# Gram blocks as two 64-row matmuls, and the tower of a tile spread over three quarters

### Which function is being tuned?

```python
e = stack([tbl_f[ids[:, f]] for f in range(39)], axis=1)         # [2048, 39, 32]
def cin(h0, h, W):                                               # W: [39, F, 128]
    return einsum('bid,bjd,ijk->bkd', h0, h, W)
conv1 = cin(e, e, W1); hidden1, final1 = conv1[:, :64], conv1[:, 64:]
conv2 = cin(e, hidden1, W2)
z = sum(concatenate([final1, conv2], axis=1), axis=2)            # [2048, 192]
h = concatenate([z, dense_ctx], axis=1)                          # [2048, 208]
h = relu(h @ W_top1 + b_top1)                                    # 512 wide
h = relu(h @ W_top2 + b_top2)                                    # 256 wide
y = h @ W_top3
```

### Which lines change?

A Gram block of four samples was one matmul of 128 rows with 160 moving columns, of which each group of 32 rows has its own 40. Now it is two matmuls of 64 rows with 80 moving columns each, rows 0 to 63 into one aux bank and rows 64 to 127 into the other; `x_diag` is half as large, and half as much of it is zero. The eight blocks of a quarter come in two steps of four (before: 3, 3 and 2), after products 3 and 6 (before: two after product 3, one after 5); each step takes both banks, and ScalarE reads both with one set of four copies, two sets per quarter instead of three. The tower of a tile leaves the second quarter of the next tile: its z step comes in that quarter after product 2, top1 in the third after product 0, top2 and y in the fourth after products 0 and 2. VectorE turns hidden after product 1 of its list (before: 3), and ScalarE holds the first factor of the quarter after next ahead of the first Gram copy (before: behind it). The ids are reordered to match.

```diff
-GCOLS = 2 * GROUPS * HALF_F
-GRAM_BLOCKS = (3, 3, 2)
+SIDES = 2
+SGROUPS = GROUPS // SIDES
+GCOLS = 2 * SGROUPS * HALF_F
+GRAM_STEPS = 2
+GBLOCKS = QBLOCKS // GRAM_STEPS
...
-HIDDEN_TURN_AT = 3
-GRAM_AT = {3: (0, 1), 5: (2,)}
-TOP2_AT = 4
+HIDDEN_TURN_AT = 1
+TOWER_AT = {(1, 2): "z", (2, 0): "top1", (3, 0): "top2", (3, 2): "y"}
+GRAM_AT = {3: 0, 6: 1}
...
-def ends_tile(n):
-    return n // QUARTERS - 1 if n % QUARTERS == 1 and n > 1 else None
+def tower_step(n, c):
+    tile, q = divmod(n - QUARTERS, QUARTERS)
+    return (TOWER_AT.get((q, c)), tile) if tile >= 0 else (None, None)
...
-        x_diag = sb("x_diag", [128, BLOCKS, 2, GROUPS, HALF_F])
+        x_diag = sb("x_diag", [128, BLOCKS, SGROUPS, 2, HALF_F])
...
-        aux_ps = [pb(f"aux_ps{s}", [128, BANK]) for s in range(2)]
+        aux_both = pb("aux_ps", [128, SIDES, BANK])
+        aux_ps = [aux_both[:, s, :] for s in range(SIDES)]
...
-            def take_gram(n, b):
+            def take_gram(n, s):
...
+                act.wait_ge(aux_ready, AUX["gram", n, s])
+                q = n % QUARTERS
+                cols = slice((q * GRAM_STEPS + s) * GBLOCKS * GROUPS, (q * GRAM_STEPS + s + 1) * GBLOCKS * GROUPS)
+                view = aux_both[:, :, 0:GBLOCKS * GCOLS].rearrange("p r (x a f) -> p a f r x", a=2, f=HALF_F)
                 for to, rows in ((gram_h, 0), (gram_x, HID)):
                     for a in range(2):
...
+                        last = copy(to[HID * a:HID * (a + 1), :, cols].rearrange("p f (r x) -> p f r x", r=SIDES),
+                                    view[rows:rows + HID, a, :, :, :])
+                last.then_inc(aux_copied, SIDES)
...
                     spread_x(t, q // 2, (0, 1))
-                if r is not None:
-                    take_z(r)
-                    take_top1(r)
+                if t and q == 1:
+                    take_z(t - 1)
+                if t and q == 2:
+                    take_top1(t - 1)
+                if t and q == 3:
+                    take_top2(t - 1)
+                    take_y(t - 1)
+                if ahead + 1 < TOTAL:
+                    hold(ahead + 1, 0)
                 if n:
                     take_gram(n - 1, 0)
                 if ahead + 1 < TOTAL:
-                    hold(ahead + 1, 0)
+                    hold(ahead + 1, 1)
                 if n:
                     take_gram(n - 1, 1)
...
+                if AUX["gram", n, s] > SIDES:
+                    pe.wait_ge(aux_copied, AUX["gram", n, s] - SIDES)
+                for k in range(GBLOCKS):
+                    block = q * QBLOCKS + s * GBLOCKS + k
+                    for r in range(SIDES):
+                        rows = slice(r * SGROUPS * DIM, (r + 1) * SGROUPS * DIM)
+                        last = nc.tensor.matmul(aux_ps[r][:, k * GCOLS:(k + 1) * GCOLS], hx[t % 2][rows, block, :],
+                                                x_diag[rows, block, :, :, :].rearrange("p g a f -> p (g a f)"),
+                                                start=True, stop=True)
+                last.then_inc(aux_ready, SIDES)
...
                 for c in range(CHUNKS):
                     sum_products(n, c)
-                    if r is not None and c == 0:
+                    step, r = tower_step(n, c)
+                    if step == "z":
                         z_step(r)
...
+                    if n and c in GRAM_AT:
+                        gram(n - 1, GRAM_AT[c])
```

More of the change, by code:

```diff
@@ L84, in number_aux_uses @@
     for n in range(TOTAL):
-        r = ends_tile(n)
         for c in range(CHUNKS):
-            if r is not None and c == 0:
-                tower(r, "z")
-            if r is not None and c == 2:
-                tower(r, "top1")
+            step, r = tower_step(n, c)
+            if step:
+                tower(r, step)
             if n and c in GRAM_AT:
[L92 to L97, removed]
+                order.extend([None, ("gram", n - 1, GRAM_AT[c])])
+    for s in range(GRAM_STEPS):
+        order.extend([None, ("gram", TOTAL - 1, s)])
     for step in ("z", "top1", "top2", "y"):
@@ L103 @@
 AUX = number_aux_uses()
-LAST_GRAM = len(GRAM_BLOCKS) - 1
+LAST_GRAM = GRAM_STEPS - 1
 def dlrm_tower(nc, dense_t, ids, tables, w1_pairs, w1_mirrored, w1_final, w2_pairs,
@@ L284, in _ @@
             nc.vector.memset(hx[0][:, :, HID + FIELDS:2 * HID], 0.0).then_inc(cleared, 1)
-            nc.vector.memset(x_diag[:].rearrange("p l a g f -> p (l a g f)"), 0.0).then_inc(cleared, 1)
+            nc.vector.memset(x_diag[:].rearrange("p l g a f -> p (l g a f)"), 0.0).then_inc(cleared, 1)
             dve.wait_ge(consts, 16 * len(CONSTS))
@@ L299, in _ @@
                     turn_hidden(turned)
-                if n >= LEAD and ends_tile(n - LEAD) is not None:
-                    sum_z1(ends_tile(n - LEAD))
+                if n - LEAD > QUARTERS and (n - LEAD) % QUARTERS == 1:
+                    sum_z1((n - LEAD) // QUARTERS - 1)
             turn_hidden(TOTAL - 1)
@@ L330, in spread_x @@
                     rows = slice(DIM * g, DIM * (g + 1))
-                    last = copy(x_diag[rows, blocks, :, g, :],
+                    last = copy(x_diag[rows, blocks, g % SGROUPS, :, :],
                                 hx[t % 2][rows, blocks, HID:HID + PADDED].rearrange("p l (f a) -> p l a f", a=2))
@@ L338, in aux_bank @@
                 return aux_ps[(AUX[use] - 1) % 2]
-            def take_gram(n, b):
[L342 to L346, removed]
+            def take_gram(n, s):
[3 more added lines that the diff above has]
+                view = aux_both[:, :, 0:GBLOCKS * GCOLS].rearrange("p r (x a f) -> p a f r x", a=2, f=HALF_F)
                 for to, rows in ((gram_h, 0), (gram_x, HID)):
                     for a in range(2):
-                        last = copy(to[HID * a:HID * (a + 1), :, col:col + blocks * GROUPS]
-                                    .rearrange("p f (l g) -> p f l g", g=GROUPS), view[rows:rows + HID, a, :, :, :])
-                last.then_inc(aux_copied, 1)
+                        last = copy(to[HID * a:HID * (a + 1), :, cols].rearrange("p f (r x) -> p f r x", r=SIDES),
+                                    view[rows:rows + HID, a, :, :, :])
+                last.then_inc(aux_copied, SIDES)
             def take_z(r):
@@ L406, in _ @@
                 if ahead + 1 < TOTAL:
-                    hold(ahead + 1, 0)
+                    hold(ahead + 1, 1)
                 if n:
                     take_gram(n - 1, 1)
[L410 to L417, removed]
                 if q % 2 == 0:
                     spread_x(t, q // 2, (2, 3))
-            for b in range(len(GRAM_BLOCKS)):
-                take_gram(TOTAL - 1, b)
+            for s in range(GRAM_STEPS):
+                take_gram(TOTAL - 1, s)
             take_z(TILES - 1)
@@ L448, in sum_products, with gram @@
                 last.then_inc(summed, 1)
-            def gram(n, b):
+            def gram(n, s):
                 t, q = divmod(n, QUARTERS)
-                if b == 0:
+                if s == 0:
                     pe.wait_ge(hidden_turned, n + 1)
                     pe.wait_ge(spread, 2 * t + q // 2 + 1)
[L455 to L461, removed]
+                if AUX["gram", n, s] > SIDES:
[8 more added lines that the diff above has]
+                last.then_inc(aux_ready, SIDES)
             def z_step(r):
@@ L510, in _ @@
             for n in range(TOTAL):
-                r = ends_tile(n)
                 for c in range(CHUNKS):
                     sum_products(n, c)
-                    if r is not None and c == 0:
+                    step, r = tower_step(n, c)
+                    if step == "z":
                         z_step(r)
-                    if r is not None and c == 2:
+                    if step == "top1":
                         top1_step(r)
[L518 to L521, removed]
+                    if step == "top2":
                         top2_step(r)
-                    if r is not None and c == 6:
+                    if step == "y":
                         y_step(r)
-            for b in range(len(GRAM_BLOCKS)):
-                gram(TOTAL - 1, b)
+                    if n and c in GRAM_AT:
+                        gram(n - 1, GRAM_AT[c])
+            for s in range(GRAM_STEPS):
+                gram(TOTAL - 1, s)
             z_step(TILES - 1)
@@ L561, in lay_out @@
         "dense_t": np.asarray(inputs["dense_ctx"]).T,
-        "ids": np.asarray(inputs["ids"]).reshape(TILES, QUARTERS, QBLOCKS, GROUPS, FIELDS)
-        .transpose(0, 3, 2, 1, 4).reshape(BATCH, FIELDS),
+        "ids": np.asarray(inputs["ids"])
+        .reshape(TILES, QUARTERS, GRAM_STEPS, SIDES, GBLOCKS, SGROUPS, FIELDS)
+        .transpose(0, 3, 5, 2, 4, 1, 6).reshape(BATCH, FIELDS),
         "w1_pairs": pairs,
```

### What does the profiler show before the change?

The page is one execution under the profiler, slowest core; times in us unless marked ns, Lnnn a source line. Parts: engine busy times, 40 slices in busy tenths (PEclk is TensorE's granted clock), DMA queues, the critical chain, the costliest instruction groups (busy, mean ns, idle before and its releaser), DMA issues.

```text
span 958.9 us, 24603 instructions
## 1 busy us (share of the span) xinstructions
PE 788.9 (82%) x10048; PEld 552.6 (58%) x10048; DVE 605.2 (63%) x547; ACT 600.3 (63%) x1250; POOL 589.5 (61%) x628
## 2 busy tenths in 40 slices
PE   0025487989899998989899988999898999999996
PEld 0002355657575766666576756666574767676765
DVE  2026277585858586785849584867858495959630
ACT  0013166785858685876858574867757585868672
POOL 6777777777777777575776767576757757200000
PEclk9997788999999999999999999999999899999999
DMA  4368688888888888888888887888888888878400
GB/s 152 44 136 205 133 206 175 211 190 208 214 188 231 177 220 179 216 182 210 199 200 225 186 221 168 222 187 214 182 205 201 190 219 176 239 176 228 142 2 1
DMA packets 193140, 174.02 MB, mean 181 GB/s; under 512 B 146618, under 2 KB 157620, under 8 KB 192900
## 3 DMA queue, kind: packets, MB, share of 16 engines
q1 hardware_dynamic: 172516, 162.05, 68.7%
q0 software_dynamic: 19968, 10.26, 7.1%
q10 hardware_dynamic: 544, 0.14, 0.1%
HBM read 157.14 MB, written 15.21 MB: 180 GB/s over the span
## 4 chain that ended last, share of the span: by engine, by line
PE 42%; DMA 19%; SPq 12%; DVE 8%; ACT 8%; issue 7%; POOL 4%; ACTq 0%; DVEq 0%
DMA array<-x_fields 19%; PE hidden_ps L443 17%; PE aux_ps L458 9%; SPq L208 6%; PE aux_ps L473 6%; SPq L199 6%; PE aux_ps L468 4%; POOL x_rows L237 4%; DVE array L268 3%; DVE pairs L268 3%; PE aux_ps L495 2%; ACT held_ps L308 2%; ACT gram_h L308 2%; ACT gram_x L308 2%; PE aux_ps L485 1%
## 5 line engine op out<-in xcount | busy, mean ns | idle before, releaser
L237 POOL DMA_INDIRECT x_rows<-in_tbl,ids_sb x624 | 589.3, 944 | 234.0 <-issue 187.2
L268 DVE TENSOR_TENSOR array<-held_ps,array 117x1024 f32<-117x1024 f32 (+1 forms) x320 | 377.8, 1214 | 263.0 <-ACT held_ps L308 247.8
L443 PE MATMUL hidden_ps<-array,w_pair 117*32 117x256 f32 (+1 forms) x5120 | 331.6, 387 | 71.1 <-DVE array L268 71.1
L308 ACT ACTIVATE held_ps<-array 117x1024 f32<-117x1024 f32 x192 | 195.9, 1021 | 153.2 <-DMA array<-x_fields 136.4
L443 PEld LDWEIGHTS hidden_ps<-array,w_pair 117*32 117x32 f32 (+1 forms) x5120 | 156.9, 111 | 180.5 <-issue 88.0
L458 PE MATMUL aux_ps<-x_diag,hx 128*128 128x160 f32 x1024 | 178.0, 318 | 60.5 <-DVE hx L276 57.8
L458 PEld LDWEIGHTS aux_ps<-x_diag,hx 128*128 128x128 f32 x1024 | 146.6, 194 | 115.5 <-DVE hx L276 73.7
L308 ACT ACTIVATE gram_h<-aux_ps 64x240 f32<-64x240 f32 (+1 forms) x384 | 131.0, 341 | 55.1 <-PE aux_ps L458 49.7
L268 DVE TENSOR_TENSOR pairs<-held_ps,array 117x1024 f32<-117x1024 f32 x128 | 155.2, 1213 | 8.3 <-DMA array<-x_fields 7.9
L443 PE MATMUL hidden_ps<-pairs,w_pair 117*32 117x256 f32 x2048 | 142.9, 387 | 0.9 <-DVE pairs L268 0.9
L308 ACT ACTIVATE gram_x<-aux_ps 64x240 f32<-64x240 f32 (+1 forms) x384 | 132.4, 345 | 4.5
(11 more groups left out here) (20 smaller groups left out, 162.9 us busy)
## 6 DMA issues: line engine op xcount, KB each, us to landing
array<-x_fields SPq DMA_DIRECT2D x896, 156.0 KB
x_rows<-in_tbl,ids_sb POOLq DMA_INDIRECT x624
x_fields<-x_rows SPq DMA_DIRECT2D x64, 104.0 KB
x_fields<-x_rows SPq DMA_DIRECT2D x64, 76.0 KB
x_fields<-x_rows SPq DMA_DIRECT2D x64, 52.0 KB
w_second<-in_w_pairs SPq DMA_DIRECT2D x1, 1280.0 KB
w_final<-in_w_final SPq DMA_DIRECT2D x1, 640.0 KB
wt<-in_w_top SPq DMA_DIRECT2D x1, 512.0 KB
```

The source lines that it names most:

```text
L237: pool.indirect_dma_start(out=x_rows[p][:, f * DIM:(f + 1) * DIM], out_offset=None, in_=tables[f], in_offset=bass.IndirectOffsetOnAxis(ap= ...
L268: nc.vector.tensor_tensor(bufs[into][0:rows, :], factor[0:rows, :], bufs[sbuf_m][0:rows, :], ALU.mult).then_inc(products, 1)
L308: return nc.scalar.activation(out, in_, ACT.Copy)
L443: last = nc.tensor.matmul(hidden_ps[n % 2][KTILE * g:KTILE * (g + 1), h * half:(h + 1) * half], w_pair[0:rows, c, h * KTILE:(h + 1) * KTIL ...
```

### How fast was the old version?

| what | value |
|---|---|
| time, median of 3 runs | 968.28 us (961.53 to 971.58) |
| time of the profiled execution | 960.74 us |
| span of the profiled execution | 958.9 us |
| TensorE matmul busy | 788.9 us (82%) |
| VectorE busy | 605.2 us (63%) |
| ScalarE busy | 600.3 us (63%) |
| GpSimd busy | 589.5 us (61%) |
| moved by DMA | 174.02 MB, mean 181 GB/s |

### What was predicted before the run?

TensorE was taken to bound the steady stretch until DMA binds; Gram blocks and two waits gave about 6.7 us per tile, counted as 5.2, so 968 less 78 is 890 us, 8 times in 10 between 862 and 930.

### Faster or slower?

Slower: a run takes 4.5% more time than it did.

| | before | changed |
|---|---|---|
| time, median | 967.51 us (961.53 to 971.58, 4 runs) | 1011.0 us (1002.92 to 1012.7, 4 runs) |
| ratio to before | | 1.0446, 95% interval 1.0375 to 1.0516 |
| span of the profiled execution | 958.9 us | 1001.1 us |
| mean granted clock of TensorE | 0.964 | 0.906 |

A forecast was written before the change was run, and what follows sets the result against it.

The forecast's parts named there:

- TensorE bounds the steady stretch: Steady stretch: TensorE, busy 50.43 of 54 us, sets the time, so removing its work saves time until DMA binds.
- DMA as a floor of 45.5 us per tile: Array loads: a tile's 10.9 MB need 45.5 us at some 239 GB/s, the rate at full share.
- The waits as gains: TensorE's list: z step's wait for Gram copies goes, 2.2 us per tile; half of 2.2 for hidden's turn goes too.
- The Gram term: Gram blocks: overlapping 64-row halves cut a block from about 0.305 to an estimated 0.20 us, 3.4 us per tile.
- all terms together: Gram blocks and both waits: about 6.7 us per tile, counted as 5.2 with DMA, 78 us for 15 tiles.
- strongest way to the other side: Gram blocks take 0.4 us without overlap, copy waits return: 968 plus 48, about 1,016 us; chance of slower 0.05.

### Why was the prediction wrong?

The prediction was 890 us, faster by 8%; measured were 1011.0 us, slower by 4.5%.

**The main cause of the measured outcome: the copies that free TensorE's banks stand in ScalarE's list behind holds (its copies of a factor into PSUM) that wait for array loads.** The change puts the hold of factor 0 of the quarter after next ahead of the first Gram copy, and lets the second Gram step need both banks. So TensorE waits for a DMA load that it needs only two quarters later: 48.3 us of its time between 300 and 840 us, up to 6.9 us at once. All 17 of these waits come behind a hold that waited for its load, and 36.8 us of them behind the hold for a tile's fourth quarter, whose loads stand in SyncE's list behind the stores of the next tile. With the copy put back ahead of that hold alone, the changed kernel took 979.06 us, 2.0% more than the kernel before instead of 4.5%, and its waits at the second Gram step fell from 48.3 to 2.7 us; the same kind of wait showed one step on, 47.4 us before the top1 step, whose bank is copied behind two more holds. With array loads of half the width and every list as the change has it, the waits at the Gram steps were 2.8 us and the time 900.63 us, against 904.36 us for the kernel before with the same loads: no loss is left. Putting back the turn of hidden alone changed nothing clear of noise (1007.83 us). The order alone is not the whole of it: in the kernel before, the same late hold, by itself, cost 1.2% (974.81 us). The long waits came with it and the tower's new places or the two banks taken at once; no run separates these.

That the rest of the loss, those 2.0%, comes from the top1 wait is read from its trace; no run took that wait away alone. The try to do so, with both copies ahead of both holds, took 1136.01 us: the holds then came so late that VectorE waited 203.6 us of 540 for its factors, against 152.6 in the changed kernel. So the cure is not simply to put copies first; an order in which neither kind of work stands behind the other's wait was not tried.

**TensorE's clock makes each long wait dearer.** After a wait of 4.56 us TensorE's granted clock was 0.50, 1.2 GHz, and the eight matmuls of top1 took 3.68 us (512.83 to the next product at 516.51), against 1.95 us (513.05 to 515.00) in the changed kernel with array loads of half the width, where the wait before them was 0.95 us. Over the stretch the mean granted clock was 0.92, before 0.98. The Trainium skill says the same of a TensorE that waits for DMA in every round ("TensorE: Matmul & The Clock Gate", section "HAM oscillation — how this bites in real kernels"): the wait throttles it and the next round starts cold; the trace agrees, with its 0.50, though here the fall came 0.7 us after TensorE had started again, at about 510.2. Where the kernel before got the late hold alone, its waits for the copies stayed within 2.3 us, the clock stayed at 0.967, and it took 974.81 us, 1.2% more. How much of the 4.5% is the clock's was not measured by itself, but the traces allow an estimate. From one top1 step to that of the next tile it is 52.6 us before, 55.7 changed, and 53.4 with the copy put back (means over 14 tiles). By its busy share between 300 and 840 us (493.66, 478.60 and 478.41 of 540), TensorE is busy for 48.1, 49.4 and 47.3 us of that and idle for 4.5, 6.3 and 6.1. So the change added 1.8 us of idle time per tile, and 1.3 us of busy time although the Gram blocks need 1.3 us less at full clock: by this estimate about 2.6 us per tile go to the lower clock. And of the 2.3 us per tile that the copy put back saved, 2.1 are busy time: it moved the wait to another step, and the clock was higher (0.94 in the stretch, against 0.92).

**The step that failed first: that TensorE bounds the steady stretch, so that what leaves its list shortens the time until DMA binds.** A busy TensorE, 50.43 of 54 us, did not mean that loads were off the path. With array loads of half the width the kernel before fell from 956.42 to 904.36 us without a matmul less. The prediction took DMA as a floor of 45.5 us per tile, far below the 52.3 us that a tile took, from 203 GB/s at a busy share of 0.85. It knew that the Gram copy would stand behind a hold that waits for loads, but took off only 1.5 us per tile for this and DMA together (6.7 to 5.2); the waits at the Gram steps alone came to 5.0 us per tile (48.3 of 540, at 56.3 us per tile). For loads act earlier than a floor does, as a wait in each quarter: they can start only when TensorE has summed the products in the buffers that they fill (SyncE waited 145.6 us for that between 300 and 840 us in the kernel before, and 155.0 with the narrower loads, so what these shortened comes after that wait), and once per tile they stand behind the next tile's stores. In the kernel before, the quarter that held the whole tower took 22 to 27 us, and the holds made in it, for the tile's fourth quarter, waited 3.8 us for their loads in all between 300 and 840 us; with the same late hold and the tower in place they waited 13.0 us, in the changed kernel 52.2. This fits a long quarter in which loads catch up; no run moved the tower alone.

**The waits as gains.** 2.2 us per tile for the z step and half of another 2.2 for the turn were booked as removed. Both were removed. But half of each went with the loads alone (22.1 to 10.4 and 22.5 to 10.2 us in the kernel before with array loads of half the width). And the new places bring waits of the same kind: with these narrower loads the changed kernel's top1 and top2, each one product behind a Gram step, wait 0.95 us apiece for its copies, as the z step did.

**The Gram term, 0.20 us per block, 3.4 us per tile.** The premise that the two 64-row halves overlap held, and the size did not. Four blocks, sixteen records, take 1.05 us at full clock (501.09 to 502.14), 0.263 us per block against 0.303 (1.82 us by six, which the prediction had as 0.305), so 1.3 us per tile. The records of single matmuls show the overlap: a matmul has two, and within a step they start in pairs, one of each half, 6 to 7 ns apart, and a pair follows the last one after 112 ns (501.260 and 501.266, then 501.371 and 501.378). In the kernel before, a record of 160 columns followed the last one after 136 ns, so two of 80 columns one after the other would take about 136, and two wholly side by side 68. The weight loads, four per block instead of two, start in pairs at the same 112 ns; that they set the pace is likely, but no run tells. The Trainium skill ("TensorEngine Tiling (Array Packing)", sections "Theoretical Speedup" and "Key Properties") gives up to 2 times for a contraction of at most 64 rows, and says that different tiles can load weights and multiply in parallel. The trace agrees that they work in parallel, and shows 1.16 times (1.82 / 6 against 1.05 / 4). With array loads of half the width, where TensorE of the kernel before was busy 519.43 of 540 us, all terms together brought 3.7 us of 904.36, and in the steady stretch 0.8 us per tile (49.5 to 48.7 from top1 step to top1 step), instead of the 78 us and 5.2 us that were counted.

**What was right, and what was luck.** The two waits that were to go went, and the halves overlap. The prediction's strongest way to the other side also named the cause, that "the copy behind the hold brings back waits as long as those removed", and gave it a chance of 0.05. That its time, 1,016 us, came close to 1011.0 is luck: all of its 48 us came from blocks of 0.4 us each, and a block took 0.263. The rows did speak for more than that chance: ScalarE waited 29.3 us for loads just before the instruction that would now stand ahead of TensorE's copy, 27 times, each time at factor 0.

### What carries over to other kernels?

On an engine that runs its list in order, ask of each instruction moved up what it waits for, and who waits for what now stands behind it; a copy that frees a bank of the busiest engine should not stand behind a load that nobody needs for two stages. But what is moved behind the copy then waits for what the copy waits for: with both copies ahead of both holds the kernel took 1136.01 us. Before counting a wait of the busiest engine as a gain, find what feeds it: a run with lighter loads tells in one go how much of the time hangs on DMA. Spreading a long stage evenly may also take away a pause in which prefetches catch up: the holds that waited 3.8 us for loads with the tower in one quarter waited 52.2 us with it spread, though other parts of the change had a share in that. And whether two matmuls overlap is read from the starts of their records, not from the time of a whole step.

### What did the runs show of the hardware?

Float32 matmul pairs on rows 0 to 63 and 64 to 127, 128 columns of weights and 80 of moving data each, into two banks, overlap in the array: their records start 6 to 7 ns apart, and a pair takes 112 ns at full clock, where two records in a row would take about 136. With the slower start of each step, a step of four blocks took 1.05 us, 0.131 us per matmul. A wait of 4.56 us was followed by a granted clock of 0.50, from 0.7 us after TensorE had started again. In the changed kernel with array loads of half the width, a wait of 0.95 us or less stood right before each of the 11 top1 steps between 300 and 840 us: 8 of them ran at full speed (1.75 us from the first record's start to the last one's), and 3 mostly at the lower clock (3.1 to 3.3 us).
